# Two-layer graph attention with a biased attention on top: source-and-target and gate products split by tokens, loads moved, orders rewritten

## The edit

The two products with 64 columns of weights are each cut into two halves of 256 tokens. The first half goes to output partitions 0 to 63, the second to 64 to 127 of the same bank. The readers follow: `target_maximum` takes two maxima and joins them, `factor_rows` and `gate_rows` run once per half. On SyncE, the load of the rows now stands at the start of the round and the load of the adjacency in its middle, one batch further ahead. The orders of units on TensorE, VectorE and ScalarE, and the ring lists with them, are rewritten in all four phases; the last pass of the SyncE loop is peeled off.

```diff
 def source_and_target(ring, r, layer):
     for k in range(KT):
         ring.wait_emptied(pe, r, ("feat", layer, k))
-        mm = nc.tensor.matmul(bank_a(ring, ("st", layer))[0:64, :], wa[:, k, :],
-                              (feat_b, feat_a)[layer][:, k, :],
-                              start=(k == 0), stop=(k == KT - 1))
+        for n in range(2):
+            mm = nc.tensor.matmul(bank_a(ring, ("st", layer))[64 * n:64 * n + 64, 0:N // 2], wa[:, k, :],
+                                  (feat_b, feat_a)[layer][:, k, n * N // 2:(n + 1) * N // 2],
+                                  start=(k == 0), stop=(k == KT - 1))
 # gates: the same, with wg, feat_b and bank_b(ring, ("ac",))

 def target_maximum(ring, r, b, layer):
-    nc.vector.tensor_reduce(t_max[32:32 + heads, layer, 0:1], bank_a(ring, ("st", layer))[32:32 + heads, :],
-                            AX_X, ALU.max).then_inc(target_max_found[layer], 1)
...
+    for part, bank in ((here, bank_a(ring, ("st", layer))[32:32 + heads, 0:N // 2]),
+                       (other, bank_a(ring, ("st", layer))[96:96 + heads, 0:N // 2])):
+        nc.vector.tensor_reduce(part[:, 0:1], bank, AX_X, ALU.max).then_inc(target_max_found[layer], 1)
+    dve.wait_ge(target_max_found[layer], b.count(4, 2))
+    nc.vector.tensor_scalar(here[:, 1:2], other[:, 0:1], 1.0, None, ALU.mult).then_inc(target_max_found[layer], 1)
+    dve.wait_ge(target_max_found[layer], b.count(4, 3))
+    nc.vector.tensor_tensor(here[:, 3:4], here[:, 0:1], here[:, 1:2], ALU.max).then_inc(target_max_found[layer], 1)
+    dve.wait_ge(target_max_found[layer], b.count(4, 4))
+    for base in (32, 96):
+        nc.vector.tensor_scalar(t_max[base:base + heads, layer, 1:2], here[:, 3:4], -1.0, None, ALU.mult)
+    for base in (0, 32, 64, 96):
+        ins = nc.vector.tensor_scalar(t_max[base:base + heads, layer, 2:3], here[:, 3:4], 1.0 - SLOPE, None,
+                                      ALU.mult)
+    ins.then_inc(t_max_ready[layer], 1)

 # factor_rows: four exponentials of 512 columns become eight of 256, each half from its own partitions
 # gate_rows: two copies of 512 columns become four of 256

-def round_of(ring, n, a, b, into, following, source):
+def round_of(ring, n, a, b, into, following, x_source, adj_source):
+    if n is not None:
+        load_x(a, x_source)
     keep_x3(b)
-    if n is not None:
-        sp.wait_ge(exp_adj_ready, a.count(IT, IT))
-        load_adj(source)
-        load_x(a, source)
     ring.wait_filled(sp, b, ("score", NU // 2 - 1))
...
     ring.wait_emptied(sp, b, ("score", 3 * NU // 4 - 1))
     load_log_adj(0, following)
+    if adj_source is not None:
+        sp.wait_ge(exp_adj_ready, n.count(IT, IT))
+        load_adj(adj_source)
     ring.wait_filled(sp, b, ("score", NU - 1))
...
 # start of TensorE's steady pass
+a_back(A, a, (0, 1))
 score(0)
-a_back(A, a, (0, 1))
 score(1)
 a_back(A, a, (2, 3))
 score(2)
 score(3)
 turn(0)
 score(4)
+score(5)
 values_3(Bb, b, 0)
 turn(1)
+score(6)
 turn(2)
-score(5)
 turn(3)
+turn(4)
 a_features(A, a, a, 1)
-turn(4)
-score(6)
+score(7)
 source_and_target(A, a, 1)
+score(8)
 values_3(Bb, b, 1)
-score(7)
-score(8)
+score(9)
...
```

More of the change, by code:

```diff
@@ L572, in round_of @@
                 store(b, into)
-            with sp.Fori(0, B - 2) as i:
-                round_of(Bb, Batch(i, 2), Batch(i, 1), Batch(i), i, i + 1, i + 2)
-            round_of(BF, None, Batch(B - 1), Batch(B - 2), B - 2, B - 1, None)
+            with sp.Fori(0, B - 3) as i:
+                round_of(Bb, Batch(i, 2), Batch(i, 1), Batch(i), i, i + 1, i + 2, i + 3)
+            round_of(Bb, Batch(B - 1), Batch(B - 2), Batch(B - 3), B - 3, B - 2, B - 1, None)
+            round_of(BF, None, Batch(B - 1), Batch(B - 2), B - 2, B - 1, None, None)
             keep_x3(Batch(B - 1))
@@ L704, in factor_rows @@
                 act.wait_ge(t_max_ready[layer], b.count(1, 1))
[L705 to L713, removed]
+                halves = [(64 * n, bank_a(ring, ("st", layer))[:, 0:N // 2], slice(n * N // 2, (n + 1) * N // 2))
+                          for n in range(2)]
+                for p, bank, columns in halves:
+                    nc.scalar.activation(rows[64:64 + heads, columns], bank[p:p + heads, :], ACT.Exp,
+                                         bias=t_max[p:p + heads, layer, 2:3], scale=1.0 - SLOPE)
+                    ins = nc.scalar.activation(high[64:64 + heads, columns], bank[p:p + heads, :], ACT.Exp,
+                                               bias=t_max[p:p + heads, layer, 2:3], scale=1.0 - SLOPE)
+                ins.then_inc(exp_rows_ready[layer], 1)
+                for p, bank, columns in halves:
+                    target = slice(p + 32, p + 32 + heads)
+                    nc.scalar.activation(rows[0:heads, columns], bank[target, :], ACT.Exp, bias=t_max[target, layer, 1:2])
+                    ins = nc.scalar.activation(rows[32:32 + heads, columns], bank[target, :], ACT.Exp,
+                                               bias=t_max[target, layer, 2:3], scale=-(1.0 - SLOPE))
+                ins.then_inc(ring.emptied["act"], 1)
             def factor_columns(ring, r, layer):
@@ L861, in pair @@
                 keep(4)
                 factor_rows(A, a, a, 1)
-                exp(6)
                 a_features(A, a, 0)
+                keep(5)
+                factor_columns(A, a, 1)
                 exp(7)
-                factor_columns(A, a, 1)
-                keep(5)
+                exp(8)
                 keep(6)
                 values_2(A, a, (0,))
-                exp(8)
+                exp(9)
                 keep(7)
-                exp(9)
+                keep(8)
                 values_2(A, a, (1,))
-                keep(8)
@@ L875, in pair @@
                 exp(10)
+                exp(11)
+                exp(12)
+                keep(9)
                 factor_rows(A, a, n, 0)
-                keep(9)
+                keep(10)
                 exp_adjacency(n, a)
-                exp(11)
                 factor_columns(A, a, 0)
-                keep(10)
-                exp(12)
+                exp(13)
                 exp_adjacency_turned(A, a, n)
                 keep(11)
-                exp(13)
                 exp(14)
+                exp(15)
@@ L887, in pair @@
                 keep(12)
                 keep(13)
-                exp(15)
+                keep(14)
                 exp(16)
                 exp(17)
-                keep(14)
+                b_features(Bb, b)
                 keep(15)
-                b_features(Bb, b)
+                q_or_k(Bb, b, a, b, "q")
                 exp(18)
                 keep(16)
-                q_or_k(Bb, b, a, b, "q")
+                exp(19)
                 keep(17)
-                exp(19)
                 exp(20)
@@ L901, in pair @@
                 keep(18)
+                b_heads(b, 0)
+                keep(19)
                 exp(21)
+                exp(22)
+                keep(20)
+                exp(23)
                 gate_rows(Bb, b, a)
+                keep(21)
+                exp(24)
                 a_heads(n, 0)
[L905 to L908, removed]
                 q_or_k(Bb, b, a, b, "k")
+                exp(25)
                 keep(22)
-                exp(23)
@@ L918, in pair @@
                 exp(27)
+                exp(28)
+                keep(25)
                 a_heads(n, 1)
-                keep(25)
+                exp(29)
                 keep(26)
-                exp(28)
-                exp(29)
+                keep(27)
                 exp(30)
                 exp(31)
-                keep(27)
                 a_heads(n, 2)
@@ L941, in keep @@
                     keep_turned(BF, b, u)
+                exp(0)
                 adjacency_logarithm(b, 1)
-                exp(0)
+                keep(0)
                 exp(1)
-                keep(0)
-                keep(1)
                 exp(2)
@@ L950, in final @@
                 a_features(AL, a, 1)
+                keep(1)
                 keep(2)
                 exp(4)
+                keep(3)
                 exp(5)
-                keep(3)
                 factor_rows(AL, a, a, 1)
@@ L957, in final @@
                 keep(4)
+                keep(5)
+                exp(7)
                 factor_columns(AL, a, 1)
-                exp(7)
-                keep(5)
-                exp(8)
                 values_2(AL, a, (0,))
                 keep(6)
+                exp(8)
+                exp(9)
                 keep(7)
+                values_2(AL, a, (1,))
                 keep(8)
-                exp(9)
-                values_2(AL, a, (1,))
                 exp(10)
+                keep(9)
                 exp(11)
-                keep(9)
+                exp(12)
+                exp(13)
                 keep(10)
-                exp(12)
                 keep(11)
+                exp(14)
                 keep(12)
-                exp(13)
-                exp(14)
+                exp(15)
```

(268 more changed lines are left out.)

234 lines of the change are left out of this document (119 added, 115 removed).

## What the kernel has to compute

```python
def graph_attention(x, bias, W, a_src, a_dst):
    h = jnp.einsum('bnd,dhk->bhnk', x, W.reshape(D, H, Dh))
    s = jnp.einsum('bhnk,hk->bhn', h, a_src)      # source term
    t = jnp.einsum('bhnk,hk->bhn', h, a_dst)      # target term
    e = leaky_relu(s[:, :, :, None] + t[:, :, None, :], 0.2) + bias[:, None]
    return heads_side_by_side(softmax(e, -1) @ h)

attn = graph_attention(layer_norm(x, g1, b1), adj, W1, a_src1, a_dst1) + x
x3 = graph_attention(layer_norm(attn, g2, b2), adj, W2, a_src2, a_dst2) + attn
# biased attention, 8 heads of 32
Q, K, V = x3 @ W_q + b_q, x3 @ W_k + b_k, x3 @ W_v + b_v
a, c = x3 @ w_g[:D], x3 @ w_g[D:]                 # gate terms
scores = Q @ K.T / sqrt(32) + a[:, :, None] + c[:, None, :] + b_g + log(adj + 1e-9)
out = softmax(scores) @ V + x3
```

## Where the time went without the edit

| | |
|---|---|
| time, 3 runs | 1572.73 us median (1570.03 to 1574.24) |
| the profiled execution | 1570.03 us; span 1568.2 us |
| TensorE busy | 1423.6 us, 91% of the span |
| ScalarE, VectorE busy | 1158.0 us (74%), 1066.4 us (68%) |
| GpSimd busy | 218.2 us (14%) |
| row statistics of batch n, first and last start in 600 to 994 us | 616.1 and 990.3 us, four passes apart |
| landing of an adjacency load, 1 MB | 6.1 us |

### One profiled run, no edit

One profiled execution on the slowest core, in us unless ns is written; L12 is line 12 of the kernel. 1 busy time (PEld: TensorE's weight loads), 2 busy tenths in 40 slices (PEclk: granted clock), 3 DMA queues, 4 the chain that ended last, 5 costly groups with the idle time before them and its releaser, 6 DMA issues.

```text
span 1568.2 us, 32776 instructions
## 1 busy us (share of the span) xinstructions
PE 1423.6 (91%) x9680; PEld 891.6 (57%) x9680; DVE 1066.4 (68%) x3190; ACT 1158.0 (74%) x2336; POOL 218.2 (14%) x192
## 2 busy tenths in 40 slices
PE   4787998999999898999989999898999989899886
PEld 2343756556574665656556565655657466565654
DVE  5855666776667767666876766677666776766544
ACT  2326778787877878787787877878787787877897
POOL 1002020110201111020111101011020111102020
PEclk9999999999999999999999999999999999999999
DMA  6005041230504214040330504124050321404050
GB/s 159 14 1 136 8 112 59 62 113 20 155 0 98 78 42 133 20 128 27 75 101 21 155 0 109 67 54 121 20 155 0 93 83 38 138 20 116 1 136 14
DMA packets 64468, 113.06 MB, mean 72 GB/s; under 512 B 14871, under 2 KB 33175, under 8 KB 64439
## 3 DMA queue, kind: packets, MB, share of 16 engines
q1 hardware_dynamic: 63334, 112.17, 26.3%
q10 hardware_dynamic: 1104, 0.53, 0.2%
HBM read 44.44 MB, written 8.39 MB: 34 GB/s over the span
## 4 chain that ended last, share of the span: by engine, by line
issue 70%; PE 11%; POOL 10%; ACT 4%; DVE 3%; DMA 1%; POOLq 1%; SPq 0%; ACTq 0%; DVEq 0%
POOL x L630 2%; POOL q_lo L608 2%; POOL rstd L601 2%; PE heads_a L1648 1%; ACT logits L783 1%; POOL qk_f L639 1%; PE ring_a L1604 1%; DVE probs_a L1210 1%; PE ring_b L1702 1%; PE ring_b L1732 1%; POOL k_lo L608 1%; POOL ac_parts L616 1%; ACT turned L796 1%; PE ring_a L1576 1%; PE heads_b L1750 1%
## 5 line engine op out<-in xcount | busy, mean ns | idle before, releaser
L783 ACT ACTIVATE logits<-logits,row_max 128x512 f32<-128x512 f32 x512 | 366.2, 719 | 69.6 <-DVE row_max L1279 67.2
L1279 DVE CUSTOM_DVE_ANT_0 logits<-ring_b,log_adj 128x512 f32<-128x512 f32 x512 | 344.2, 688 | 106.6 <-issue 75.3
L796 ACT ACTIVATE turned<-ring_b 128x512 f32<-128x512 f32 x512 | 289.7, 594 | 130.2 <-PE ring_b L1732 129.3
L1210 DVE SCALAR_TENSOR_TENSOR probs_a<-ring_a,fc_cols,exp_adj_t 128x512 f32<-128x512 f32 x480 | 327.0, 744 | 13.7 <-PE ring_a L1624 13.7
L1732 PE MATMUL ring_b<-ident,logits 128*128 128x128 f32 x2048 | 293.7, 276 | 16.2 <-ACT logits L783 11.3
L1732 PEld LDWEIGHTS ring_b<-ident,logits 128*128 128x128 f32 x2048 | 239.0, 141 | 93.5 <-issue 25.3
L1648 PE MATMUL heads_a<-probs_a,v 128*32 128x512 f32 x1024 | 247.1, 603 | 3.4 <-ACT heads L736 1.7
L1648 PE MATMUL heads_a<-probs_a,fc_cols 128*32 128x512 f32 x1024 | 247.0, 602 | 0.0
L1724 PE MATMUL ring_b<-k_stack,q_stack 100*128 100x512 f32 x512 | 232.9, 484 | 3.2 <-ACT turned L796 2.2
L608 POOL TENSOR_TENSOR q_lo<-qk_f,q_hi 128x512 fp32r<-128x512 f32 x32 | 41.1, 1285 | 639.3 <-ACT q_hi L766 639.3
L1648 PEld LDWEIGHTS heads_a<-probs_a,v 128*32 128x32 f32 x1024 | 52.7, 109 | 128.7 <-issue 87.7
(11 more groups left out here) (128 smaller groups left out, 2131.3 us busy)
## 6 DMA issues: line engine op xcount, KB each, us to landing
adj_rows<-in_adj_dram SPq DMA_DIRECT2D x16, 1024.0 KB, 6.1
log_adj<-in_adj_dram SPq DMA_DIRECT2D x32, 512.0 KB, 3.4
q_stack<-q_hi SPq DMA_DIRECT2D x128, 128.0 KB, 2.3
k_stack<-k_hi SPq DMA_DIRECT2D x128, 128.0 KB, 2.4
x_rows<-in_x_dram SPq DMA_DIRECT2D x16, 512.0 KB, 6.7
q_stack<-q_lo SPq DMA_DIRECT2D x64, 128.0 KB, 2.4
k_stack<-k_lo SPq DMA_DIRECT2D x64, 128.0 KB, 2.4
x_kept<-x SPq DMA_DIRECT2D x16, 512.0 KB, 3.5
```

The source lines that it names most:

```text
L783: nc.scalar.activation(tile, tile, ACT.Exp, bias=row_max[:, it, h:h + 1], scale=-1.0, accum_out=row_sum[:, it, h:h + 1]).then_inc(probs_b_ ...
L796: nc.scalar.activation(turned[:, n % TURNED, :, t * P:(t + 1) * P], bank_b(ring, ("turned", u)).rearrange("p (j i) -> p j i", i=P), ACT.Co ...
L1210: nc.vector.scalar_tensor_tensor(probs_a[:, (p + 1) % 2, k, jt, :], bank_a(ring, ("g", h)), fc_cols[:, 0, jt, 32 + h:33 + h], turned_exp[: ...
L1279: nc.vector.tensor_tensor_reduce(logits[:, u % LOG_BUFS, :], bank_b(ring, ("score", u)), log_adj[:, it, :], -1.0, FAR, ALU.add, ALU.min, r ...
```

## Expected

TensorE was taken to set the pace in the steady passes. The terms 1572.7 - 32 - 18 + 8 were given as 1515 us; keeping a little over half the saving gave 1540 us, 8 in 10 between 1514 and 1568.

## Measured

New time over old: 1.0023, so close to no change.

The changed kernel takes 1577.52 us (median of 11 runs, 1573.47 to 1578.89) against 1573.92 us before (11 runs); the ratio is 1.0023, 95% interval 1.0013 to 1.0033. It is slower by 0.2%, where 2% faster was forecast.

The account below looks back on a forecast made before the run.

Parts of the forecast that it names:

- About 3 us more on engines with slack: ScalarE's four 0.68 us row exponentials become eight of at most 0.47 us, and VectorE gets a longer chain of small steps.
- 8 us for new waits: Allowance in the forecast total for waits the change would newly create: 8 us added.
- 0.7 us saved per product, about 32 us.: TensorE, three split products per pass: 2.1 us saved per pass, about 32 us over 16 batches.
- the values' wait: TensorE's 12.6 us wait for score banks before third-layer values: about half goes, 1.3 us per pass, some 18 us.
- VectorE's 2.4 us wait: VectorE's wait for x_rows, 12.2 us in five passes: the earlier load of the rows takes it away.
- The new orders I count as neutral.: Rewritten orders of units on the engines: claimed to neither gain nor cost time.
- The sum: Whole kernel: 1572.7 - 32 - 18 + 8, given as 1515 us, with a little over half of the saving kept.
- The named way to the other side: Longer source-and-target chain and new orders: TensorE waits about 3.5 us more per pass than saved, 1590 us; slower 0.10.

## Looking back

### Why the prediction was wrong

**The main cause.** The change came out 3.6 us slower because the split made the readers of the split products slower, and that cost more than the faster products saved. With the products left whole and only their readers (row maxima, row exponentials, gate copies) cut into halves, the old kernel took 1644.0 us, 70.3 us more. The split products themselves gave back 27.6 us of this: with products and readers split, and loads and orders as before, it took 1615.5 us. Moving the loads is worth 28.9 us alone (1544.8 us). With the loads moved, the split costs 53.8 us (1599.2 us), and the new orders bring 21.3 of them back: -28.9 + 53.8 - 21.3 = +3.6.

**"About 3 us more on engines with slack", "8 us for new waits".** This is the step that failed. The prediction saw that ScalarE and VectorE would work about 3 us longer per pass, counted it as slack, as both were busy for under 80% of a steady stretch, and priced it at 8 us. But the work lies in a chain: product, maximum, exponentials, release of the bank, and then TensorE's next piece in that two-bank ring, and TensorE takes its pieces in order. From the start of the maximum to the end of the last exponential the first layer's chain took 3.75 us before and 5.84 us with the split, 2.1 us more, while the product became only 0.85 us shorter; TensorE, which had not waited for these rows, now waited 1.50 us. In the kernel with halved readers alone a pass became 4.2 us longer (ten pass lengths: 975.4 us against 933.6 before). TensorE did the same matmuls in both. It stood idle 2.5 us more per pass, most of it waiting for the factor rows of the two layers. And it was busy 1.6 us more per pass, at a granted clock of 0.98 instead of 1.00. Two such chains stand in a pass, with the split together 4.0 us longer (the second layer's went from 3.97 to 5.83 us), but not all of that became waiting: that the pass grew by about as much is chance.

**The clock had no term in the sum.** With halved readers those 1.6 us per pass came with a lower clock. In one pass of that kernel it stood at 0.81 and 0.62 from 648 to 654 us, around a wait of 1.99 us. A wait of 2.11 us in the kernel before stood beside 0.84 and 0.59 (618 to 624 us), but there the mean over ten passes was 1.00. Why the clock falls in some passes and not in others is open. In the whole change TensorE's busy time fell by 6.6 us only (1423.6 to 1417.0 us), where 32 us were forecast, at a mean granted clock of 0.969 instead of 0.989.

**The change itself shows the same.** Against the same loads and orders with whole products (1560.0 us), the split made TensorE busy 6.2 us less in ten passes and idle 19.0 us more; its wait for the factor rows to leave their bank alone went from 3.2 to 11.7 us. How much of the longer chain is VectorE's share (1.11 to 2.25 us) and how much ScalarE's (2.64 to 3.59 us) was not run apart.

**The gate product** is the counter-test. Its readers were cut in the same way, but TensorE never waits for them: with it alone split the kernel took 1567.3 us, 6.4 us less than before, about half of what the shorter product saves.

The Trainium skill, in TensorEngine Tiling (Array Packing), section PSUM Bottleneck, says that tiling speeds up TensorE "but not PSUM evacuation". The trace agrees, and goes further: the four row exponentials of 0.68 us that read the tiled product became eight of 0.47 us.

**"0.7 us saved per product, about 32 us."** Right. The products went from 1.94 us to 1.23 and 1.08 us (the prediction's own figures, 1.94 less 1.1 us, give 0.8 saved). Between the two kernels that differ in them alone, TensorE was busy 25.1 us less in ten passes, 7.9 us came back as idle time, and the whole time fell by 27.6 us.

**"About half" of the values' wait goes with the earlier load of the rows, "some 18 us".** The mechanism fits, and the size was too small. With the loads alone the wait for free banks fell from 12.6 to 2.8 us in five passes, 2.0 us per pass, and a pass became (933.6 - 912.8) / 10 = 2.1 us shorter: nearly all of VectorE's 2.4 us wait counted, 28.9 us in total. The adjacency's load moved with it, and what it gives by itself was not run.

**"The new orders I count as neutral."** Not neutral, and of either sign. With whole products and new loads they cost 15.2 us (1560.0 against 1544.8 us). With the split and new loads they bring 21.3 us (1599.2 to 1577.5 us). They hide 36.5 of the 53.8 us that the split costs under the new loads; the other 17.3 us remain.

**The sum.** 1572.7 - 32 - 18 + 8 is 1530.7, not 1515, so the forecast of 1540 kept over three quarters of the expected gain and not "a little over half". The slip did not cause the miss: both figures count 8 us for the longer readers.

**The named way to the other side**, a longer source-and-target chain that makes TensorE wait longer than the split saves, was the one that came, at 1577.5 and not 1590 us. Its size was not worked out: 3.5 us per pass would make 49 us over the 14 steady passes, 31 us after the 18 for the loads, and not the 17 us that 1590 stands for. It was given one chance in ten, though half of the chain's growth could be worked out beforehand: four exponentials of 0.68 us against eight of 0.47 us are a microsecond more in every chain. The other half, the maximum's extra steps, was measured only afterwards.

**A cause that fell.** In the trace after, the most visible new wait is TensorE's 2.3 us for the first exponential of each pass, behind a logarithm that now stands ahead of it, followed by a clock of 0.5. Putting the logarithm back in the changed kernel gave 7.3 us and a full clock there, but the same spot then waited for another release; moving it forward in the old kernel cost nothing that can be measured (1573.8 us). In the changed kernel it is a real but small loss; it is not why the gain is missing.

### What to carry to other kernels

Before a product is spread over the array so that it runs in half the time, count the reading instructions along with it: if each half has to be read by its own instruction, the fixed part of every reader is paid twice. Price that time by who waits for the end of the chain, not by how busy the reading engine is. And when a change mixes three ideas, run each alone: here the load order by itself was the best kernel of all that were measured.

### What was not expected of the hardware

- An exponential of 8 rows took 0.677 us for 512 columns and 0.465 us for 256. If the rest goes with the width, 2 x 0.465 - 0.677 = 0.25 us of it does not, as an estimate. The row maximum did the same: 0.68 us whole, 0.88 us for the two halves. With the steps that join the halves, VectorE's part went from 1.11 us (632.95 to 634.06) to 2.25 us (651.41 to 653.66).
- The Trainium skill, in ScalarE: Activation LUTs, section What ACT_TABLE_LOAD costs, gives an activation with a pointer bias, on 128 partitions, as about 280 ns plus 0.833 ns per column. The slope agrees (212 ns measured between 256 and 512 columns, 213 by the page); both measured times lie some 30 ns below the page's.
- A product with 64 columns of weights, cut into two halves of 256 tokens side by side, took 1.08 us against 1.93 us in one piece, 1.8 times as fast, with weight loads of 0.135 us each.
- The low clock cost less than the busy time it added. In the changed kernel it stood at 0.53 and 0.50 for six microseconds at the head of the pass shown, behind a wait of 2.48 us for the first exponential. With the logarithm put back behind that exponential, TensorE was busy 13.4 us less in ten passes (860.5 against 874.0 us, granted clock 1.00 against 0.97), but idle 5.1 us more, and the whole kernel was 7.3 us faster.
